# One of four score products computed twice in every unit of a sparse-attention kernel

## The chip, the core and the metric

The kernel runs on one core of a Trainium2 chip. The metric is the device time of one execution in microseconds (us); lower is better. The engines are named as in the profile: PE is TensorE (matrix products), PEld its weight loads, DVE is VectorE, ACT is ScalarE, POOL is GpSimd, SP is the engine that issues most transfers.

## What is computed

Three layers follow one another: a grouped convolution, an attention that picks its queries by sampled keys, and a mixture of experts. The change lies in the attention. Its part of the reference that matters here:

```python
Q, K, V = proj(Wq, bq), proj(Wk, bk), proj(Wv, bv)        # 16 sequences, 16 heads of 16, 1024 tokens
K_sample = K[:, :, sample_idx, :]                         # 512 sampled keys
scores_sample = einsum('bhsd,bhud->bhsu', Q, K_sample) / scale
M = scores_sample.max(axis=-1) - scores_sample.mean(axis=-1)
_, top_idx = top_k(M, u)                                  # the queries that get a full attention
```

The maximum over 512 sampled keys for each of 1024 tokens and 16 heads, for each of 16 sequences, is the bulk of the layer.

## The kernel before, in words

The work on a maximum is cut into **units**. A unit is one tile of 128 tokens and one pair of heads: 8 tiles by 8 pairs make 64 units for a sequence, and 16 sequences make 1024 units. The 512 keys are held in two halves of 256: the first half as it is, the second as its difference from the first. The maximum of a pair (a, b) is then a + relu(b - a).

Each unit goes through three engines. The function `units` stands in the program of each of them:

- PE (line 1543) makes four products of 128x128 weights (a tile of queries, `q_st`) with 256 columns (`k_st`): first two of part 1 (the differences, one for each head j of the pair) into one PSUM bank, then two of part 0 (the first half of the keys) into another bank. The tensor of these banks is `a_ps_sc`; it has two sets of two banks, used in turn by even and odd units. Before part 1 PE waits until ACT has read this set's bank two units earlier (`s_gain`), before part 0 until DVE has done so (`s_max`).
- ACT (line 1043) takes the relu of part 1 into `gain`, one instruction for both heads, after waiting for `g_pe`, and until DVE has finished the unit two before (`s_max`).
- DVE (line 1253) adds part 0 to `gain` and takes the maximum, one instruction for each head, each followed by a short read of the accumulator into `mx`. It waits for `s_gain` and `s_pe`.

PE's products of the units are written as two inner loops:

```python
for part, used, done in ((1, s_gain, g_pe), (0, s_max, s_pe)):
    ...
    for j in range(2):
        ins = pe.matmul(ps_sc[:, u % 2, part, HALF * j:HALF * j + HALF], ...)
    ins.then_inc(done, 1)
```

The first sequence's 64 units run alone, one after another. After that, a step of the outer loop, `body(k, left)`, handles several sequences at once: it picks the queries of sequence k (DVE's chain of `max`, `max_index`, `match_replace`), gathers them, attends with them in five chunks (lines 1568 to 1618) and spreads the rows back (line 1635); it makes keys and values for sequence k+1 (lines 1449 to 1451, `keys` and `values`); it prepares sequence k+2 (`turn_tokens`, `sampled_keys`, `queries`). In between, at fixed places, it computes the 64 units of sequence k+1. How many stand at each place is written out by hand in three tables, one for each of the engines: `PE_UNITS`, `ACT_UNITS` and `DVE_UNITS`. Each engine works its own program in order. There are 16 steps, 15 with units in them; below, a step is a stretch from one start of `turn_maxima` (line 1550) to the next.

The convolution ahead and the experts behind have no units.

Of the kernel before, what the change touches and what calls it, by code (L numbers as in the profile page):

```python
# [31 lines left out]
def later(b):  # L32
    return not isinstance(b, int) or b > 0
# [542 lines left out]
def attention_program(nc, xn_tok, t_tok, t2_tok, wq, wk, wv, wo, bq, bk, bv, bo, sample_idx,  # L576
# [6 lines left out]
    with ExitStack() as ctx:  # L583
# [858 lines left out]
        def _(pe):  # L1442
# [87 lines left out]
            def units(f, first, count):  # L1530

                for u in range(first, first + count):
                    n = UNITS * f + u
                    hp, i = u // TILES, u % TILES
                    s = hp % STACKS
                    if i == 0:
                        pe.wait_ge(stack_in[s], 16 * STACK_DMAS * (2 * f + hp // STACKS + 1))

                    for part, used, done in ((1, s_gain, g_pe), (0, s_max, s_pe)):
                        if later(f) or u >= 2:  # L1540
                            pe.wait_ge(used, n - 1)
                        for j in range(2):
                            ins = pe.matmul(ps_sc[:, u % 2, part, HALF * j:HALF * j + HALF], q_st[:, s, P * i:P * i + P],  # L1543
                                            k_st[:, s, j, HALF * part:HALF * part + HALF], start=True, stop=True)
                        ins.then_inc(done, 1)
# [92 lines left out]

            def body(k, left):
                some = placer(units, k + 1, PE_UNITS if left > 1 else None)  # L1640
                ready = [False]

# [92 lines left out]

            pe.wait_ge(mean_ok, 2)
            units(0, 0, UNITS)
            project_first(1)
            body(0, B)
# [1322 lines left out]
```

## Time and profile before

| | |
|---|---|
| time, median of three runs | 3504.11 us (3483.82 to 3508.71) |
| time of the profiled execution | 3487.57 us |
| its span, first to last instruction | 3485.8 us |
| mean granted TensorE clock | 0.908 of full speed |
| PE / PEld / DVE / ACT busy | 86% / 68% / 61% / 48% of the span |
| products of the units (line 1543) | 4096, from 356.2 to 2569.7 us |

The span is the part of the time that the trace covers; 1.8 us of the profiled execution's time lie around it. Busy time counts an engine as working from an instruction's start to its end, and products on PE overlap, so PE's busy share overstates how full it is.

### The profile page before, as it was taken

The page shows a single profiled execution, that of the slowest core. Times are in us where ns is not written, and L with a number is a line of the kernel's source. Part 1 is how long each engine was busy: PE and PEld are TensorE (multiplying, and loading weights), DVE is VectorE, ACT ScalarE, POOL GpSimd, SP SyncE. Part 2 cuts the span into 40 slices and gives each one's busy share as a digit, 9 for nine tenths or more (in the row PEclk, how much of TensorE's full clock was granted, in tenths as well). Part 3 has the DMA queues.
Part 4 walks back from the last instruction along what each step waited for, and adds up shares of the span by engine and source line. Part 5 has one row for each costly group of instructions (what it writes and reads, how often), then busy time and mean ns, then how long its engine had stood idle before and what let it go on. Part 6 is the DMA issues. An engine that isn't in the chain of part 4 may idle for free. (4 is left out here: it accounts for less than half of the span.)

```text
span 3485.8 us, 67315 instructions
## 1 busy us (share of the span) xinstructions
PE 2983.5 (86%) x20880; PEld 2387.1 (68%) x20880; DVE 2138.3 (61%) x7608; ACT 1671.6 (48%) x3061; POOL 677.1 (19%) x632
## 2 busy tenths in 40 slices
PE   7994888989888888888888988889856899967999
PEld 3443667767676676776767767677644788856888
DVE  4663777565776766667666576666752677653443
ACT  2663654444545545355453544545522666522443
POOL 4882020220202202112021120210210100032000
PEclk9997999888899998899888899889967899988999
DMA  5984443232433333324233233332312655334443
GB/s 157 284 256 146 110 108 96 85 90 70 103 93 92 89 86 83 103 82 99 77 81 101 84 89 86 83 102 66 92 56 68 215 172 175 116 108 96 166 142 109
DMA packets 275251, 393.57 MB, mean 113 GB/s; under 512 B 42961, under 2 KB 205921, under 8 KB 270945
## 3 DMA queue, kind: packets, MB, share of 16 engines
q1 hardware_dynamic: 264544, 367.15, 36.4%
q0 software_dynamic: 10496, 24.13, 2.9%
q8 instruction: 70, 1.15, 0.1%
q14 instruction: 141, 1.15, 0.1%
HBM read 149.75 MB, written 105.05 MB: 73 GB/s over the span
## 5 line engine op out<-in xcount | busy, mean ns | idle before, releaser
L1253 DVE CUSTOM_DVE_ANT_0 a_gain<-a_ps_sc,a_gain 128x256 f32<-128x256 f32 x2048 | 769.5, 421 | 341.9 <-ACT a_gain L1043 223.8
L1543 PE MATMUL a_ps_sc<-a_k_st,a_q_st 128*128 128x256 f32 x4096 | 815.0, 333 | 142.0 <-DVE a_mx L1253 113.4
L1043 ACT ACTIVATE a_gain<-a_ps_sc 128x512 f32<-128x512 f32 x1024 | 595.4, 599 | 508.8 <-PE a_ps_sc L1543 406.4
L1543 PEld LDWEIGHTS a_ps_sc<-a_k_st,a_q_st 128*128 128x128 f32 x4096 | 625.3, 211 | 287.5 <-DVE a_mx L1253 184.1
L913 POOL DMA_INDIRECT a_xr<-xn_tok,a_pick_row x80 | 77.7, 972 | 1699.3 <-DVE a_pick_row L1296 1605.2
L426 PE MATMUL f_ps_conv<-f_pad,f_w_all 32*32 32x512 f32 x4608 | 212.8, 630 | 10.9 <-DMA f_bias_t<-conv_b 9.1
L1610 PEld LDWEIGHTS a_ps_w<-a_probT,a_v_tok 128*128 128x128 f32 x1536 | 209.5, 219 | 15.6 <-issue 15.0
L1610 PE MATMUL a_ps_w<-a_probT,a_v_tok 128*128 128x128 f32 (+1 forms) x1536 | 215.9, 304 | 0.5 <-ACT a_probT L1074 0.5
L1588 PE MATMUL a_ps_w<-a_kT,a_q_bd 128*128 128x512 f32 (+1 forms) x384 | 195.1, 640 | 10.3 <-DVE a_q_bd L1306 7.1
L931 POOL TENSOR_SCALAR a_hot<-a_iota,a_pick_f 128x256 fp32r<-128x256 f32 (+1 forms) x160 | 180.7, 1144 | 1.4
L1253 DVE DVE_READ_ACCUMULATOR2_ANT a_mx<- 128x1 f32 x2048 | 169.1, 83 | 0.0
L1058 ACT ACTIVATE a_prob<-a_ps_w,a_mneg 128x1024 f32<-128x1024 f32 (+1 forms) x80 | 89.2, 1115 | 143.3 <-DVE a_mneg L1319 143.3
L1314 DVE TENSOR_REDUCE a_rmax<-a_ps_w 128x1 f32<-128x1024 f32 (+1 forms) x80 | 97.7, 1222 | 91.7 <-PE a_ps_w L1588 91.7
L1635 PE MATMUL a_ps_w<-a_d_hi,a_hot 128*128 128x256 f32 x640 | 150.1, 289 | 1.0 <-issue 1.0
L426 PEld LDWEIGHTS f_ps_conv<-f_pad,f_w_all 32*32 32x32 f32 x4608 | 83.5, 105 | 83.2 <-issue 74.1
L1635 PE MATMUL a_ps_w<-a_d_lo,a_hot 128*128 128x256 f32 x512 | 131.4, 288 | 0.0
L2863 DVE TENSOR_TENSOR s_act_f<-s_silu,s_ps_gu 128x512 f32<-128x512 f32 x64 | 44.0, 687 | 141.1 <-ACT s_silu L2800 141.1
L1635 PEld LDWEIGHTS a_ps_w<-a_d_hi,a_hot 128*128 128x128 f32 x640 | 120.6, 198 | 2.6 <-issue 2.6
L1588 PEld LDWEIGHTS a_ps_w<-a_kT,a_q_bd 128*128 128x128 f32 (+1 forms) x384 | 62.6, 179 | 80.4 <-issue 67.5
L2923 PE MATMUL s_ps_gu<-s_xT_hi,s_w_hi 128*128 128x512 f32 x256 | 104.7, 409 | 11.9 <-DVE s_xT_lo L2854 11.9
L2525 PE MATMUL r_ps_g<-r_x_hi,s_w_hi 128*128 128x512 f32 x256 | 106.3, 415 | 7.6 <-ACT r_w_down L2145 7.5
L1269 DVE MAX8 a_top<-a_m_work 16x8 f32<-16x1024 f32 x80 | 97.2, 1215 | 10.9 <-DVE a_row_next L1236 3.6
(275 smaller groups left out, 6563.1 us busy)
## 6 DMA issues: line engine op xcount, KB each, us to landing
a_q_st<-a_q_hi SPq DMA_DIRECT2D x256, 128.0 KB
a_q_st<-a_q_lo SPq DMA_DIRECT2D x256, 128.0 KB
f_xin<-x SPq DMA_DIRECT2D x32, 512.0 KB, 8.3
f_xres<-x SPq DMA_DIRECT2D x64, 256.0 KB, 4.7
t_tok<-f_t_sb SPq DMA_DIRECT2D x16, 1024.0 KB, 7.8
xn_tok<-f_xn_sb SPq DMA_DIRECT2D x16, 1024.0 KB, 4.5
a_xn<-xn_tok SPq DMA_DIRECT2D x16, 1024.0 KB, 6.0
a_k_st<-a_ks_hi SPq DMA_DIRECT2D x512, 32.0 KB
```

The costliest lines, as they stand in the source:

```text
L426: ins = pe.matmul(ps_conv[32 * j:32 * j + 32, q, :], w_all[32 * q:32 * q + 32, h, tap, :], pad[32 * q:32 * q + 32, s, h, y:y + HH, WIDE * ...
L931: pool.tensor_scalar(hot[0:n, a % 2, c, :], iota[0:n, :], pick_f[0:n, c:c + 1], -2.0 * P * a, ALU.subtract, ALU.is_equal).then_inc(hot_ok, 1)
L1043: act.activation(gain[:, u % 2].rearrange("p a s -> p (a s)"), ps_sc[:, u % 2, 1, :], ACT.Relu).then_inc(s_gain, 1)
L1253: ins = dve.tensor_tensor_reduce(gain[:, u % 2, j, :], ps_sc[:, u % 2, 0, HALF * j:HALF * j + HALF], gain[:, u % 2, j, :], 1.0, NEG, ALU.a ...
L1269: dve.max(top8[:, r, :], m_work[:, :]).then_inc(top_step, 1)
L1314: dve.tensor_reduce(rmax[0:n, c:c + 1], ps_w[0:n, 2:4, :].rearrange("p a f -> p (a f)"), AX.X, ALU.max).then_inc(rmax_ok, 1)
L1543: ins = pe.matmul(ps_sc[:, u % 2, part, HALF * j:HALF * j + HALF], q_st[:, s, P * i:P * i + P], k_st[:, s, j, HALF * part:HALF * part + HA ...
L1588: ins = pe.matmul(ps_w[0:n, 2 + y, :], q_bd[:, j, 0:n], kT[:, m, tok(y)], start=(j == 0), stop=(j == len(halves) - 1))
L1610: ins = pe.matmul(ps_w[:, 0, j * P:j * P + n], v_tok[:, i, P * m:P * m + P], probT[:, i, 0:n], start=(i == 0), stop=(i == TILES - 1))
L1635: ins = pe.matmul(ps_w[:, a, C * i:C * i + C], hot[:, a % 2, c, P * i:P * i + P], part[:, c, :], start=(c == 0 and part is d_hi), stop=(n ...
L2525: ins = pe.matmul(ps_g[:, HALF_RING[m], :], w[:, h, cols], x[:, h, :], start=(i == 0), stop=(i == len(passes) - 1))
L2923: ins = pe.matmul(ps_gu[:, g % 2, u, :], w[:, h, cols], x[:, h, at], start=(i == 0), stop=(i == len(passes) - 1))
```

## The change

In part 0 of every unit, the product of the first head (j = 0) is issued twice, with the same operands, into the same half of the same bank; then the product of the second head follows as before. Part 1 is not touched. A unit has five products instead of four, 5120 instead of 4096 in all, each with its weight load. No wait and no semaphore is added, and the order of all else is as it was.

```diff
@@ -1539,7 +1539,7 @@
                     for part, used, done in ((1, s_gain, g_pe), (0, s_max, s_pe)):
                         if later(f) or u >= 2:
                             pe.wait_ge(used, n - 1)
-                        for j in range(2):
+                        for j in (0, 1) if part else (0, 0, 1):
                             ins = pe.matmul(ps_sc[:, u % 2, part, HALF * j:HALF * j + HALF], q_st[:, s, P * i:P * i + P],
                                             k_st[:, s, j, HALF * part:HALF * part + HALF], start=True, stop=True)
                         ins.then_inc(done, 1)
```

## Rows read from the trace of the kernel before

**Rows 1.** The page: busy time, share of the span and instructions of each engine.
```profile
PE 2983.5 (86%) x20880; PEld 2387.1 (68%) x20880; DVE 2138.3 (61%) x7608; ACT 1671.6 (48%) x3061; POOL 677.1 (19%) x632
```

**Rows 2.** The page's costliest groups: busy, mean of one; idle before and its releaser.
```profile
L1253 DVE CUSTOM_DVE_ANT_0 a_gain<-a_ps_sc,a_gain 128x256 f32<-128x256 f32 x2048 | 769.5, 421 | 341.9 <-ACT a_gain L1043 223.8
L1543 PE MATMUL a_ps_sc<-a_k_st,a_q_st 128*128 128x256 f32 x4096 | 815.0, 333 | 142.0 <-DVE a_mx L1253 113.4
L1043 ACT ACTIVATE a_gain<-a_ps_sc 128x512 f32<-128x512 f32 x1024 | 595.4, 599 | 508.8 <-PE a_ps_sc L1543 406.4
L1543 PEld LDWEIGHTS a_ps_sc<-a_k_st,a_q_st 128*128 128x128 f32 x4096 | 625.3, 211 | 287.5 <-DVE a_mx L1253 184.1
```

**Rows 3.** Windows, one for a step: length, busy by engine, granted clock, DMA.
```profile
566.60:712.40 145.80, 126.59 (x717) 104.23 (x716) 96.87 (x359) 71.88 (x133) 24.19 (x23) 0.88 0.33 89
712.40:862.40 150.00, 129.37 (x718) 104.92 (x717) 96.83 (x359) 72.01 (x133) 24.16 (x23) 0.87 0.32 86
...
1002.90:1142.80 139.90, 119.24 (x718) 95.91 (x717) 96.56 (x359) 71.27 (x133) 24.18 (x23) 0.95 0.34 92
...
2153.30:2302.90 149.60, 129.08 (x718) 104.98 (x717) 96.64 (x359) 71.96 (x133) 24.18 (x23) 0.87 0.32 86
```

**Rows 4.** Windows of one step, four stretches: busy PE, PEld, DVE, ACT, POOL.
```profile
1166.00:1200.00 34.00, 25.11 (x124) 20.42 (x123) 24.04 (x96) 18.72 (x39) 15.19 (x15) 0.80 0.52 132
1200.00:1244.00 44.00, 39.89 (x251) 31.41 (x251) 29.68 (x133) 27.36 (x51) 9.01 (x9) 1.00 0.27 66
1244.00:1251.00 7.00, 5.09 (x31) 3.58 (x30) 4.60 (x23) 5.56 (x10) 0.00 (x0) 1.00 0.00 0
1251.00:1282.10 31.10, 28.98 (x199) 25.79 (x198) 20.36 (x80) 12.34 (x24) 0.00 (x0) 1.00 0.28 106
```

**Rows 5.** The same four stretches, line 1543 alone: busy PE, PEld.
```profile
1166.00:1200.00 34.00, 17.59 (x80) 14.34 (x80) 0.80 0.52 132
1200.00:1244.00 44.00, 20.34 (x107) 14.90 (x107) 1.00 0.27 66
1244.00:1251.00 7.00, 4.44 (x24) 3.04 (x23) 1.00 0.00 0
1251.00:1282.10 31.10, 7.62 (x48) 6.36 (x48) 1.00 0.28 106
```

**Rows 6.** Timeline of PE at two places: start, length, engine, line.
```profile
835.15 2.08 PE L1543 MATMUL a_ps_sc<-a_k_st,a_q_st 128*128 128x256 f32 x8
837.02 0.41 PE L1635 MATMUL a_ps_w<-a_d_hi,a_hot 128*128 128x256 f32 x1
...
1263.24 0.64 PE L1543 MATMUL a_ps_sc<-a_k_st,a_q_st 128*128 128x256 f32 x4
1263.71 0.28 PE L1635 MATMUL a_ps_w<-a_d_hi,a_hot 128*128 128x256 f32 x1
```

**Rows 7.** Timeline of the first sequence's units: [idle before <- releaser].
```profile
384.37 1.60 PE L1543 MATMUL a_ps_sc<-a_k_st,a_q_st 128*128 128x256 f32 x8 [0.30 <-DVE a_mx L1253]
...
385.27 0.60 ACT L1043 ACTIVATE a_gain<-a_ps_sc 128x512 f32<-128x512 f32 x1 [0.26 <-DVE a_mx L1253]
```

**Rows 8.** Timeline of PE late in two steps: [idle before <- releaser].
```profile
825.76 6.92 PE L1610 MATMUL a_ps_w<-a_probT,a_v_tok 128*128 128x64 f32 x32
...
1246.53 0.50 PE L1543 MATMUL a_ps_sc<-a_k_st,a_q_st 128*128 128x256 f32 x2 [0.59 <-DVE a_mx L1253]
1247.42 0.50 PE L1543 MATMUL a_ps_sc<-a_k_st,a_q_st 128*128 128x256 f32 x2 [0.38 <-ACT a_gain L1043]
1248.50 1.43 PE L1543 MATMUL a_ps_sc<-a_k_st,a_q_st 128*128 128x256 f32 x8 [0.58 <-DVE a_mx L1253]
...
1252.40 3.68 PE L1610 MATMUL a_ps_w<-a_probT,a_v_tok 128*128 128x64 f32 x32
```

**Rows 9.** Windows around a fall of the clock, and without one: busy by engine, clock.
```profile
817.00:821.40 4.40, 2.84 (x15) 1.78 (x13) 2.69 (x14) 3.50 (x7) 0.00 (x0) 1.00 0.00 0
821.40:838.50 17.10, 16.43 (x74) 14.45 (x73) 5.41 (x27) 4.46 (x9) 0.00 (x0) 0.50 0.24 95
```

## The prediction

> **What bounds the kernel now.** I read the page first, for the engine with the most work: PE is busy for 86% of the span, DVE for 61%, ACT for 48% [rows 1]. That alone settles nothing, as the change touches only the attention, and there PE, ACT and DVE pass each unit from hand to hand. The costliest groups show this: before its products of line 1543 PE stood idle for 142.0 us, most of it for DVE, while DVE stood idle for 341.9 us before its maxima, most of it for ACT, and ACT for 508.8 us, most of it for PE [rows 2]. Three engines that each wait for the next are a loop; the question is how much of the time PE is the one that ends last.
>
> So I cut the span into the 15 steps that hold units, and one step into stretches. Two things are to be seen. The steps do not last equally long: three are shown at 145.8, 150.0 and 149.6 us and one at 139.9, with the same instructions (717 or 718 products in each), and the long ones have a granted clock of 0.87 or 0.88, the short one 0.95 [rows 3]. By this table seven of the 15 steps are long, the first at 566.6 us and the last at 2153.3; the rest take 140.5 us or less. And within a step PE is nearly full from 1200 to 1244 us (39.9 of 44.0 us) and from 1251 to 1282 (29.0 of 31.1), but not from 1166 to 1200 (25.1 of 34.0, DVE 24.0, clock 0.80), where DVE picks queries, nor from 1244 to 1251 (5.1 of 7.0) [rows 4].
>
> **The price of one copy.** At the full clock four products of line 1543 take 0.47 us from the start of the first to the start of the next line, 1263.24 to 1263.71, so one costs 0.1175 us with its weight load. At half clock eight take 1.87 us, 835.15 to 837.02, so 0.234 us [rows 6]. The mean of 333 ns in the page's group is the length of an overlapped product and no price. That the copy has the weights of its neighbour saves nothing: before has one load for each of its 4096 products, though the four of a unit share their weights [rows 2].
>
> **What of it lies on the path.** The copy stands behind PE's wait for DVE and ahead of the signal to DVE, so it delays this unit's maximum and everything behind it in PE's order. Where PE next waits for something that its own delayed work did not set, the wait swallows it.
>
> *The first sequence, 64 units.* PE waits for DVE for each unit here. At 384.37 us PE goes on after DVE; the next relu starts at 385.27 and was released by DVE, not by PE [rows 7]. By then PE's four products, 0.47 us, have long been issued. The copies are hidden by this loop of ACT and DVE; I take 3 us, with bounds of 0 and all 64 copies, 7.5 us.
>
> *A step, by stretch* [rows 4, 5]. Products of line 1543, over four, give the units.
> - 1166 to 1200: 20 units. At a clock of 0.80, which is 60% at 2.4 GHz and 40% at 1.2, a copy costs 0.6 x 0.1175 + 0.4 x 0.234 = 0.164 us, so 3.3 us if all count. PE is idle for 8.9 us here and DVE nearly as busy as PE. I take half: 1.65.
> - 1200 to 1244: 26.75 units, 3.14 us if all count. PE's idle time is 4.1 us, and it lies in waits for a transposed row or a masked result that another engine made from PE's own work; the copies behind that work in PE's order are swallowed, those ahead of it are not. I take 65%: 2.05.
> - 1244 to 1251: 6 units, 0.7 us. Here PE waits 0.59, 0.38 and 0.58 us in a row for DVE, ACT and DVE [rows 8]. A third: 0.25.
> - 1251 to 1282: 12 units, 1.4 us; PE is full of work that doesn't depend on units. 85%: 1.2.
>
> Together 5.15 us a step, 77 us for 15 steps, 80 with the first sequence. The bounds: every copy counts, 3.3 + 3.14 + 0.7 + 1.4 = 8.5 a step, 128 us and 7.5, 136 in all; or the last stretch and a third of the second alone, 2.4 a step, 36 us.
>
> **What the clock gives back.** In a long step the clock falls at 821.4 us for 17.1 us, straight after 4.4 us in which PE had work for 2.84 us [rows 9]. This is the place of the waits of 0.59, 0.38 and 0.58 us [rows 8]. In the 17.1 us PE is full, so what falls there is paid: the 32 products of line 1610 take 6.92 us instead of 3.68 [rows 8]. The three long steps of rows 3 have a mean of 148.5, 8.6 us over the short one of 139.9, so that is the price of a long step. Each unit in the thin stretch now has five products for four, so PE works more in it, and fewer steps should fall. How many I can't read from before; between none (0 us) and all seven (60 us) I take three, 26 us, as the waits stay and the copies add only a quarter to the products between them.
> The Trainium skill (TensorE: Matmul & The Clock Gate, Part 1: The HAM clock gate) says that the throttled state is the default and that activity releases it. By that rule more products in a thin stretch speak against a slowdown of the full price; the falls after thin stretches agree with it.
>
> **The sum**, against the profiled execution's own time: 3487.57 + 80 - 26 = 3541.6, say 3542 us. That execution lies 16.5 us under the median of 3504.11, which is as much as two long steps; so 3542 is 1.6% over its own execution and 1.1% over the median. About 1% is what a measurement of this kernel can tell from no change.
>
> **The rivals.**
> 1. *PE ends last nearly everywhere and the clock gives nothing back.* For it: the loop of rows 2 is tight, so a path that is now just shorter than the longest will itself become the longest, and my shares may be low. Against it: PE's idle time in every stretch. With 100 us to 136 us and no gain: 3588 to 3624; with my 80 us alone, 3568.
> 2. *The copies lie in idle time.* PE is idle for 17.0 us of the four stretches of a step (116.1 less 99.1) and the copies need 8.5 at most [rows 4]. If only the lower bound is paid and the clock gives back two steps: 3487.6 + 36 - 17 = 3507, no change. Against it: idle time ahead of a copy can't take it in. The skill (Perfetto Trace Analysis, Identifying the Most-Contended Engine) says that matmul busy time misjudges PE's headroom and the share of weight loads is the better measure; by that PE would be 68% full, not 86%, and this rival gains. The stretch to 1244 has weight loads busy for 31.4 of 44.0 us.
> 3. *The clock wins: faster.* The thin stretches of each step, from 1166 to 1200 and at 1244, stay at 2.4 GHz because of the copies. All seven long steps become short, 60 us; and in the stretch at 0.80, where half-clock work fills 40% of 34.0 us, or 13.6 us, ending that would free up to half of it, 6.8 us, were PE alone; since DVE is busy for 24.0 of the 34.0, I price it at 3 us a step, 45. Then 3487.6 + 36 - 60 - 45 = 3419 with the low price of the copies and 3463 with mine. It decides when the clock returns more than the copies take, 5.15 us in every step; against it is that a wait for DVE's choice of queries, with no unit to put in, starts the first fall of a step.
> 4. *The copy is not executed*, or its weight load is dropped and it costs little: then 3504, no change. Against it, 4096 loads for 4096 products [rows 2].
>
> **How the numbers follow.** The forecast, a price near 80 us and a clock gain of 10 to 45 us, 3522 to 3565: 0.50. Rival 1, 3565 and up: 0.24. Rival 2, 3490 to 3522: 0.17. Rival 3: 0.07. Rival 4: 0.02. Over 1% slower than 3504 begins at 3539; of the forecast's own span a little over half lies above, 0.29, and all of rival 1: 0.53. Within 1%: the rest of the forecast, rivals 2 and 4: 0.41. Over 1% faster: rival 3 less a little, 0.06. The range of 3497 to 3595 leaves out rival 3, the lower tail of rival 2 and the upper half of rival 1, about 0.2.
>
> **What the profile after would show.** Line 1543 with 5120 products and 5120 loads, the products adding no new wait (if fewer loads, rival 4). Step lengths: short ones at about 145 us instead of 139.9 (a short step over 147 speaks for rival 1, under 143 for rival 2). Fewer than seven long steps in 15, with the half-clock stretch of 17.1 us gone from some of them; if seven or more are left, the clock term was wrong, and 26 us go back on. The first sequence's units take the same 75 us. In the stretch of choosing queries the clock stays near 0.80; if it is over 0.9, rival 3 is at work. Convolution and experts don't move.

## The result, and the profile after

The change made the kernel faster: 3445.52 us (median of four runs, 3439.37 to 3456.14) against 3493.97 for the kernel before in the same comparison. The ratio is 0.9845, interval 0.9806 to 0.9884. I had forecast 3542 us and a slowdown of about 1%; the time lies below my range. What happened is the first half of rival 3, to which I gave 0.07.

The profiled execution took 3443.13 us, span 3441.3 us, mean granted clock 0.946 (before 0.908). The page of the kernel after, engines and the groups of the units, which answer to [rows 1, 2]:

```profile
PE 2959.5 (86%) x21904; PEld 2413.9 (70%) x21904; DVE 2141.5 (62%) x7608; ACT 1675.7 (49%) x3061; POOL 675.8 (20%) x632
...
L1543 PE MATMUL a_ps_sc<-a_k_st,a_q_st 128*128 128x256 f32 x5120 | 885.6, 315 | 125.8 <-DVE a_mx L1253 103.4
...
L1543 PEld LDWEIGHTS a_ps_sc<-a_k_st,a_q_st 128*128 128x128 f32 x5120 | 722.4, 203 | 238.3 <-DVE a_mx L1253 158.8
```

All 1024 copies are there, each with its weight load, and yet PE's total busy time went down, from 2983.5 to 2959.5 us: work that used to run at half clock does so no longer. The steps show it. Windows, one for a step, of the kernel after (columns as in [rows 3]); the third is the longest of its 15 steps:

```profile
707.15:847.83 140.68, 120.67 (x782) 101.26 (x780) 96.94 (x359) 71.79 (x133) 24.17 (x23) 0.98 0.34 92
847.83:987.77 139.94, 119.98 (x781) 99.82 (x781) 97.01 (x359) 71.79 (x133) 24.17 (x23) 0.99 0.35 93
...
1270.92:1413.97 143.05, 123.50 (x782) 104.05 (x781) 97.01 (x359) 71.91 (x133) 24.17 (x23) 0.95 0.34 91
```

Before, seven steps of 15 lasted 145.8 to 150.0 us at a clock of 0.86 to 0.88. After, none does. The 15 steps together took 2140 us before (431.3 to 2571.4 us) and 2096 after (428.7 to 2525.1): 44 us less, nearly the whole difference of the spans, 44.5. What lies ahead of the steps became 2.6 us shorter, and what lies behind them 1.7 us longer (914.4 to 916.1).

One step is cut into five stretches, at the same places of the program each time: its start, the first line 1568 (gathered rows), the fourth chunk's line 1618, the last chunk's line 1610, the first line 1635 (spreading), its end. The third of the five is called the thin stretch below. Of the kernel before, a long step:

```profile
712.44:757.72 45.28, 35.90 (x204) 29.36 (x202) 35.63 (x96) 20.62 (x39) 6.13 (x6) 0.89 0.47 111
757.72:816.70 58.98, 51.51 (x297) 39.50 (x298) 36.42 (x161) 34.01 (x63) 18.04 (x17) 0.94 0.31 77
816.70:825.76 9.06, 7.40 (x36) 5.59 (x35) 5.17 (x27) 6.27 (x13) 0.00 (x0) 0.76 0.00 0
825.76:837.02 11.26, 10.69 (x45) 9.35 (x45) 2.44 (x12) 1.57 (x4) 0.00 (x0) 0.50 0.23 91
837.02:862.39 25.37, 23.82 (x141) 21.12 (x141) 17.13 (x65) 9.54 (x18) 0.00 (x0) 0.90 0.24 89
```

and a short one:

```profile
1142.77:1187.69 44.92, 36.56 (x204) 30.64 (x202) 35.37 (x95) 20.50 (x39) 6.14 (x6) 0.85 0.48 112
1187.69:1244.83 57.14, 49.55 (x296) 38.66 (x297) 36.59 (x163) 33.79 (x63) 18.06 (x17) 0.97 0.31 79
1244.83:1252.40 7.57, 5.67 (x37) 4.09 (x36) 5.03 (x26) 5.91 (x13) 0.00 (x0) 1.00 0.00 0
1252.40:1258.83 6.43, 5.86 (x46) 5.01 (x45) 2.45 (x11) 1.58 (x5) 0.00 (x0) 1.00 0.16 61
1258.83:1282.14 23.31, 21.76 (x142) 19.44 (x141) 17.17 (x65) 9.58 (x18) 0.00 (x0) 1.00 0.33 124
```

The same of the kernel after, a step of the usual kind:

```profile
847.83:892.59 44.76, 34.77 (x217) 28.56 (x217) 35.64 (x95) 20.53 (x39) 6.14 (x6) 0.96 0.47 110
892.59:949.60 57.01, 50.81 (x331) 40.95 (x331) 36.76 (x164) 34.12 (x63) 18.02 (x17) 1.00 0.32 83
949.60:957.51 7.91, 6.02 (x42) 4.79 (x41) 4.93 (x26) 5.90 (x12) 0.00 (x0) 1.00 0.00 0
957.51:964.06 6.55, 5.98 (x49) 5.30 (x47) 2.45 (x11) 1.57 (x4) 0.00 (x0) 1.00 0.17 66
964.06:987.77 23.71, 22.39 (x150) 20.22 (x149) 17.22 (x65) 9.67 (x18) 0.00 (x0) 1.00 0.33 122
```

Two things are to be read here. The long step loses most of its time in the last three stretches, 45.7 us against 37.3 in the short one, 8.4 of 10.6 us, and each of the three has a lower clock. And the copies cost little: against the short step the five stretches changed by -0.16, -0.13, +0.34, +0.12 and +0.40 us. In the first two the clock is higher, too, which may hide the price; in the last three, at the full clock in both, the copies cost 0.86 us, where the last 16 of the 64 units stand, 1.9 us if every copy counted. Over all 15 steps the last three stretches took 618.3 us before and 571.5 after, the first two 1521.8 and 1524.9: the gain is in the last three.

Why they cost so little shows in PE's timeline of the thin stretch of the kernel after, which answers to [rows 8]:

```profile
949.97 0.50 PE L1543 MATMUL a_ps_sc<-a_k_st,a_q_st 128*128 128x256 f32 x2
951.06 0.62 PE L1543 MATMUL a_ps_sc<-a_k_st,a_q_st 128*128 128x256 f32 x3 [0.59 <-DVE a_mx L1253]
952.18 0.50 PE L1543 MATMUL a_ps_sc<-a_k_st,a_q_st 128*128 128x256 f32 x2 [0.50 <-ACT a_gain L1043]
953.26 1.55 PE L1543 MATMUL a_ps_sc<-a_k_st,a_q_st 128*128 128x256 f32 x10 [0.58 <-DVE a_mx L1253]
955.03 0.62 PE L1543 MATMUL a_ps_sc<-a_k_st,a_q_st 128*128 128x256 f32 x3 [0.22 <-DVE a_mx L1253]
```

The row of before that follows the last one of [rows 8] on line 1543 is

```profile
1250.27 0.51 PE L1543 MATMUL a_ps_sc<-a_k_st,a_q_st 128*128 128x256 f32 x2 [0.34 <-DVE a_mx L1253]
```

The waits of before are all there, 0.59, 0.50 and 0.58 us for 0.59, 0.38 and 0.58. From the third of them to the next, PE starts at the same distance as before: 953.26 to 955.03 is 1.77 us, as 1248.50 to 1250.27 was, with ten products in it for eight, and the wait at the end shrank from 0.34 to 0.22 us. There the wait takes the copies in. From the first to the second it does not: 951.06 to 952.18 is 1.12 us where 1246.53 to 1247.42 was 0.89, and this is most of the 0.34 us by which the stretch grew.

### The profile page after: what moved, and what is told of

Read it like the earlier page. It is cut to its first block and busy times, and to the rows that moved or that the text cites. A ratio compares the mean times of both kernels' runs of the same rounds, so it can differ in the third digit from the quotient of the medians.

```text
span 3441.3 us, 69363 instructions
## 1 busy us (share of the span) xinstructions
PE 2959.5 (86%) x21904; PEld 2413.9 (70%) x21904; DVE 2141.5 (62%) x7608; ACT 1675.7 (49%) x3061; POOL 675.8 (20%) x632
## 5 line engine op out<-in xcount | busy, mean ns | idle before, releaser
L1543 PE MATMUL a_ps_sc<-a_k_st,a_q_st 128*128 128x256 f32 x5120 | 885.6, 315 | 125.8 <-DVE a_mx L1253 103.4
L1543 PEld LDWEIGHTS a_ps_sc<-a_k_st,a_q_st 128*128 128x128 f32 x5120 | 722.4, 203 | 238.3 <-DVE a_mx L1253 158.8
L1610 PEld LDWEIGHTS a_ps_w<-a_probT,a_v_tok 128*128 128x128 f32 x1536 | 183.4, 196 | 15.1 <-issue 14.4
L1588 PE MATMUL a_ps_w<-a_kT,a_q_bd 128*128 128x512 f32 (+1 forms) x384 | 184.2, 609 | 10.3 <-DVE a_q_bd L1306 7.1
L1610 PE MATMUL a_ps_w<-a_probT,a_v_tok 128*128 128x128 f32 (+1 forms) x1536 | 190.2, 280 | 0.5 <-ACT a_probT L1074 0.5
```

What stands on the lines that cost most here:

```text
L1588: ins = pe.matmul(ps_w[0:n, 2 + y, :], q_bd[:, j, 0:n], kT[:, m, tok(y)], start=(j == 0), stop=(j == len(halves) - 1))
L1610: ins = pe.matmul(ps_w[:, 0, j * P:j * P + n], v_tok[:, i, P * m:P * m + P], probT[:, i, 0:n], start=(i == 0), stop=(i == TILES - 1))
```

## The experiments

My theory after the result (A): the copies hold the clock where PE has little to do, above all in the thin stretch ahead of the last chunk, and most of them fit into idle time. Its rival (B): the clock has nothing to do with where the copies stand; any added time shifts the steps, and with that the falls. Units are counted within a sequence, 0 to 63; units 48 to 53 stand in the thin stretch, 46 and 47 just ahead of it. A fall is a time at the lower of the two clocks, 0.50 (1.2 GHz). The long falls, from the thin stretch through the last chunk, last 17.1 us in the kernel before; it has eight, one in each of the seven long steps and one in the last step, which has fewer products and so took only 131.8 us. The short falls of that kernel last 3.4 to 10.2 us. The kernel before was timed again in each comparison, with medians from 3484.74 to 3504.12 us, so what is compared from one to another is the ratio.

**Copies in the thin stretch alone.** The short diff against the change, here and below:

```diff
-for j in (0, 1) if part else (0, 0, 1):
+for j in (0, 0, 1) if not part and 46 <= u < 54 else (0, 1):
```

> Only units 46 to 53 of each sequence, those in and beside the thin stretch of a step, get the copy. Theory A (the copies keep PE busy enough in the thin stretch, so the 17 us falls of the clock stay away, and nearly all of the gain is this): the falls of 17 us go from seven or eight to two or fewer, long steps vanish, time 3425 to 3455. Theory B (any added work shifts the steps against the clock gate, or the gain is spread over all the small falls of a step): 0.9 us a step is too little to matter, long steps remain, time 3475 to 3500.

Measured: 3451.78 us against 3504.12, ratio 0.985, interval 0.9799 to 0.9902. An eighth of the copies gives the whole gain. No fall of 17 us is left; all steps but the first two and the last two take 140 to 146 us, the rest of the spread coming from short falls. Theory A held, B missed by 23 us at least.

**Copies everywhere else.**

```diff
-for j in (0, 1) if part else (0, 0, 1):
+for j in (0, 1) if part or 46 <= u < 54 else (0, 0, 1):
```

> All units but 46 to 53 get the copy. Theory A: the 17 us falls stay in about half of the steps, and the copies now show their cost of some 2 us a step, less what they save in the small falls: 3485 to 3520. Theory B: the time is that of the full change, 3440 to 3460.

Measured: 3500.82 us against 3504.12, ratio 0.9985, interval 0.9957 to 1.0013: no change. Seven eighths of the copies, and the long steps are back: in nine of 15 the last chunk ran at half clock. One of its steps, the 11.69 us after its thin stretch, and its stretch from gathered rows to the thin one (window by window, as above):

```profile
842.46:989.61 147.15, 127.47 (x774) 107.03 (x773) 96.91 (x359) 71.89 (x133) 24.19 (x23) 0.92 0.33 87
953.42:965.11 11.69, 11.12 (x47) 9.78 (x47) 2.86 (x14) 1.78 (x4) 0.00 (x0) 0.50 0.26 102
887.58:944.35 56.77, 50.58 (x328) 40.74 (x329) 36.54 (x161) 33.89 (x63) 18.05 (x17) 1.00 0.32 79
```

The fall stands where it stood before. That these copies don't show as a loss has its reason in the third row: at a clock of 1.00 the stretch with most units takes 56.77 us with its copies, in before's short step 57.14 us without them at 0.97. What they cost is paid by the short falls they prevent: the first two stretches of all 15 steps took 1521.6 us, for 1521.8 before.

**A narrow copy.** The copy is 32 columns wide, with the same weight load:

```diff
+if part == 0:
+    pe.matmul(ps_sc[:, u % 2, 0, 0:32], q_st[:, s, P * i:P * i + P], k_st[:, s, 0, 0:32], start=True, stop=True)
-for j in (0, 1) if part else (0, 0, 1):
+for j in range(2):
```

> In every unit the copy has 32 columns in place of 256, with the same weight load, so it takes PE about the time of its weight load, near the 0.1175 us of a full copy, but does little in the array. Theory A: the falls of 17 us stay, and the cost is that of the copies: 3490 to 3530. Theory B (the longer step is what moves the falls): 3440 to 3460, like the full change.

Measured: 3581.8 us against 3504.12, ratio 1.022, interval 1.0168 to 1.0272. The direction is A's, the size beyond what I gave: every one of the 15 steps now falls in the thin stretch, not half of them. A step of this kernel, and its 11.70 us after the thin stretch:

```profile
1176.68:1326.77 150.09, 132.61 (x781) 110.61 (x780) 96.91 (x359) 71.98 (x133) 24.20 (x23) 0.89 0.32 86
1289.12:1300.82 11.70, 11.13 (x48) 9.80 (x48) 2.44 (x12) 1.58 (x4) 0.00 (x0) 0.50 0.26 104
```

Eleven of its steps took 150.1 to 150.5 us, so a longer step doesn't by itself hold the clock. That steps of one length all fall may mean that rival B has a part of the truth, and how a step falls depends on how the one before ended; this was not tested.

**Narrow in the thin stretch alone.** All other units have the full copy:

```diff
+if part == 0:
+    cut = 32 if 46 <= u < 54 else HALF
+    pe.matmul(ps_sc[:, u % 2, 0, 0:cut], q_st[:, s, P * i:P * i + P], k_st[:, s, 0, 0:cut], start=True, stop=True)
-for j in (0, 1) if part else (0, 0, 1):
+for j in range(2):
```

> The full change with one difference: in units 46 to 53 the copy has 32 columns in place of 256. All counts of instructions and weight loads are those of the full change. If what holds the clock in the thin stretch is the work in the array: falls of 17 us in half of the steps or more, 3490 to 3530. If it is the length or the timing of the stretch: as the full change, 3440 to 3455.

Measured: 3511.2 us against 3498.83, ratio 1.0043, interval 1.0006 to 1.0079. With the instructions of the full change, one for one, and eight units of 64 different, the gain is gone and the half-clock stretch is back, in 12 of 15 steps of the profiled execution (3530.42 us, the longest of its ten):

```profile
1163.77:1311.47 147.70, 127.87 (x781) 107.74 (x780) 96.99 (x359) 71.90 (x133) 24.15 (x23) 0.92 0.32 87
1276.07:1287.76 11.69, 11.12 (x48) 9.78 (x47) 2.44 (x12) 1.57 (x4) 0.00 (x0) 0.50 0.26 102
```

The weight loads, the number of instructions and the order are the change's, and so is the timing up to the fall: in the step shown, the products after the thin stretch's first waits start at 1267.83, 1268.94 and 1270.02 us, 1.11 and 1.08 us apart, as they do 1.12 and 1.08 with full copies. In the steps that did not fall, the thin stretch takes as long as with full copies (7.91 us), and a narrow copy (line 1544 of this kernel) holds PE about as long as a full one, 0.13 us from its start to that of the next product (line 1547):

```profile
1711.87:1719.75 7.88, 5.98 (x42) 4.74 (x41) 4.94 (x26) 5.89 (x12) 0.00 (x0) 1.00 0.00 0
...
1716.22 0.28 PE L1544 MATMUL a_ps_sc<-a_k_st,a_q_st 128*128 128x32 f32 x1
1716.35 0.71 PE L1547 MATMUL a_ps_sc<-a_k_st,a_q_st 128*128 128x256 f32 x4
```

What differs is the number of columns of the copies, 32 for 256. This settles A against B for the falls of 17 us.

**Two copies in every unit**, to see the bare price:

```diff
-for j in (0, 1) if part else (0, 0, 1):
+for j in (0, 1) if part else (0, 0, 0, 1):
```

> Two copies in every unit, three products of head 0 in part 0. With the clock already held by one copy, the second shows the bare price. Theory A with copies mostly in idle time: 1.5 to 3 us a step over the change, 3465 to 3490, no falls of 17 us. If the copies cost the 5 us a step of my prediction: 3520 or more. If the second copy again lifts the clock in the small falls: 3435 to 3450.

Measured: 3490.91 us against 3504.12, ratio 0.9978, interval 0.9948 to 1.0008, just above the span I gave: the second copy takes away nearly all that the first had gained. There is no 17 us fall in it. Its step, in the five stretches:

```profile
860.16:905.67 45.51, 36.97 (x231) 31.21 (x230) 35.75 (x96) 20.38 (x39) 6.13 (x6) 0.92 0.46 108
905.67:964.59 58.92, 54.10 (x364) 44.80 (x365) 36.90 (x162) 34.41 (x63) 18.02 (x17) 1.00 0.32 80
964.59:972.86 8.27, 6.60 (x48) 5.53 (x47) 5.01 (x26) 5.77 (x12) 0.00 (x0) 1.00 0.00 0
972.86:979.66 6.80, 6.23 (x50) 5.55 (x49) 2.44 (x12) 1.57 (x4) 0.00 (x0) 1.00 0.21 80
979.66:1004.02 24.36, 23.22 (x159) 21.15 (x157) 17.15 (x65) 9.54 (x18) 0.00 (x0) 1.00 0.31 115
```

The last four stretches, at the full clock in both kernels, are longer by 1.91, 0.36, 0.25 and 0.65 us than with one copy, 3.2 us in all, where the first copy cost 0.86 us in the last three.

**Copies where PE is thinly used, none where it is dense.**

```diff
-for j in (0, 1) if part else (0, 0, 1):
+for j in (0, 0, 1) if not part and (u < 22 or 46 <= u < 54) else (0, 1):
```

> The copy only in units 0 to 21 and 46 to 53 of each sequence: those after the choice of queries, up to the first of the chunks, and those of the thin stretch. The 34 dense units of the full change have none. If the copies pay by holding the clock where PE is thinly used and cost where it is dense, this beats the full change by the price of the dense copies, 1 to 2 us a step: 3415 to 3435. If dense copies are free, as the copies outside the thin stretch were on balance, it is the full change again: 3440 to 3455.

Measured: 3431.81 us against 3498.83, ratio 0.9802, interval 0.9748 to 0.9857, inside what I gave if dense copies cost something.

**The same, with a second copy in units 48 to 51.**

```diff
-for j in (0, 1) if part else (0, 0, 1):
+for j in (0, 1) if part or 22 <= u < 46 or u >= 54 else (0, 0, 0, 1) if 48 <= u < 52 else (0, 0, 1):
```

> As the run before, with two copies in units 48 to 51, between the waits of the thin stretch. With two copies in all units no fall was left there, with one a few short ones. If the short ones are worth something: 3 to 10 us less than the run before, 3410 to 3430. If the second copy costs as much as it holds: the same as that run within 5 us.

Measured: 3432.36 us against 3498.83, ratio 0.9809, interval 0.9759 to 0.9859: the same as the run before. The second and the last of the five stretches of one step, both at the full clock:

```profile
887.78:944.28 56.50, 49.19 (x306) 38.52 (x307) 36.56 (x162) 33.99 (x63) 18.02 (x17) 1.00 0.31 80
...
958.75:982.05 23.30, 21.74 (x142) 19.43 (x141) 17.19 (x65) 9.56 (x18) 0.00 (x0) 1.00 0.33 125
```

Here is the price of a first copy in dense units, with the clock held in both: 57.01 less 56.50 is 0.51 us for the 24 units 22 to 45, and 23.71 less 23.30 is 0.41 us in the last stretch. At 0.1175 us each the 24 copies would be 2.8 us if all counted.

**The dense copies put back.**

```diff
-for j in (0, 1) if part else (0, 0, 1):
+for j in (0, 1) if part else (0, 0, 0, 1) if 48 <= u < 52 else (0, 0, 1):
```

> The full change with a second copy in units 48 to 51 alone: against the run with copies in units 0 to 21 and 46 to 53 and two in 48 to 51 (3432), it adds the 34 dense copies of a sequence, with the clock held in both. By the stretches measured so far (57.0 against 56.5 us up to the thin stretch, 23.7 against 23.3 in the last) the 34 copies cost about 1 us a step: 3440 to 3455. By my prediction's shares they would cost some 3 us a step: 3470 to 3480.

Measured: 3439.53 us against 3484.74, ratio 0.9843, interval 0.9775 to 0.9911. It lies just under the cheap case, and some 30 us below what my shares would have made of it. The interval overlaps that of the run without the dense copies (0.9809), so their price is read from the stretches above and not from the difference of the two times.

**Twice in the dense units.**

```diff
-for j in (0, 1) if part else (0, 0, 1):
+for j in (0, 1) if part else (0, 0, 0, 1) if 22 <= u < 46 or 48 <= u < 52 else (0, 0, 1) if u < 54 else (0, 1):
```

> Two copies in the 24 units 22 to 45 and in 48 to 51, one in 0 to 21 and in 46, 47, 52 and 53, none in the last ten. If a first copy is cheap because it fits into PE's short waits and a second no longer fits, the stretch up to the thin one takes 58.4 to 59 us at the full clock, against 57.0 with one copy and 56.5 with none, and the time is 3455 to 3475. If copies cost the same one after the other: 57.5 us and 3440 to 3450.

Measured: 3472.36 us against 3484.74, ratio 0.9952, interval 0.9919 to 0.9985. The stretch up to the thin one, in a step in which the clock held:

```profile
896.13:954.37 58.24, 53.08 (x355) 43.63 (x356) 36.88 (x164) 34.17 (x63) 18.06 (x17) 1.00 0.32 80
```

None, one and two copies in units 22 to 45 make it 56.50, 57.01 and 58.24 us: 0.51 us for the first, 1.23 for the second, a little less than I expected of the second. This fits a price that rises as PE's short waits fill. The time is at the upper end of what I gave for that, partly because short falls in the thin stretch came back: 14 of 15 steps have one there, two had in the run before. The products inside the thin stretch are the same in both runs, so what stands there does not alone decide on the short falls; why they came back was not tried.

## Why the prediction was wrong, point by point

**The price of one copy, 0.1175 us at the full clock.** Borne out: every copy has its own weight load, 5120 for 5120, and ten products of the kernel after take 1.19 us, from 973.87 to 975.06 us, 0.119 each.

**What of it lies on the path: the step that failed, with the next.** I took 5.15 us for a step, from shares of 50%, 65%, a third and 85%. At the held clock the 24 dense copies that I put at 65% cost 0.51 of 2.8 us, 18%. The last stretch, which I took as 85% because PE is full of work that doesn't depend on units, paid 0.40 us and the one ahead of it 0.12, of the 1.2 that I gave them together. I had looked at PE's busy share there and not for the wait that ends last. It was in the trace of before, in the last products of the units ahead of the end of the step (timeline of PE):

```profile
1272.35 1.11 PE L1543 MATMUL a_ps_sc<-a_k_st,a_q_st 128*128 128x256 f32 x8
...
1273.87 0.50 PE L1543 MATMUL a_ps_sc<-a_k_st,a_q_st 128*128 128x256 f32 x2 [0.41 <-ACT a_gain L1043]
1275.52 0.74 PE L1543 MATMUL a_ps_sc<-a_k_st,a_q_st 128*128 128x256 f32 x4 [1.14 <-DVE a_mx L1253]
```

What is added ahead of such waits is taken in by them: in the kernel after, with ten products ahead of it for eight, the wait that was 0.41 us is 0.18 us, and the starts keep their distances, 1.52 us and then 1.64 for 1.65:

```profile
977.86 1.34 PE L1543 MATMUL a_ps_sc<-a_k_st,a_q_st 128*128 128x256 f32 x10
979.38 0.50 PE L1543 MATMUL a_ps_sc<-a_k_st,a_q_st 128*128 128x256 f32 x2 [0.18 <-ACT a_gain L1043]
981.02 1.31 PE L1543 MATMUL a_ps_sc<-a_k_st,a_q_st 128*128 128x256 f32 x8 [1.14 <-DVE a_mx L1253]
```

My lower bound, 36 us, was this whole last stretch and a third of the second; at 0.52 and 0.51 us a step the two paid some 15 us, so it was no bound for them. The first sequence, which I put at 3 us, took 75.08 us before and 74.94 after: its copies don't show.

**What the clock gives back: the other half of the miss.** The mechanism and the place were right, the size was not. I took three of seven long steps, 26 us, since "the waits stay and the copies add only a quarter to the products between them". The waits did stay, and still all seven long steps went, 60 us by my own price of a long step, and with them the fall of the last step, which I had not counted. In the first two stretches the time at half clock went down too, from 235.5 us in all 15 steps to 129.7, which I gave nothing in the forecast. The quarter of added work was enough. Before, some steps fell there and some did not, with the same instructions; I read this as chance, and not as a sign that little would tip it. That reading is mine, after the result.

The Trainium skill (TensorE: Matmul & The Clock Gate, Part 1: The HAM clock gate) has activity release the throttle. By that rule I would have let more steps recover; the run with copies in the thin stretch alone, with no fall of 17 us left in it, agrees with it. With narrow copies there the falls stayed (ratio 1.0043), though PE was held about as long.

**The sum.** Of +80 - 26 us, the profiled executions show -44. By stretches, the last three lost 46.8 us in the 15 steps. The copies cost 0.86 us of them in each step, 13 in all, so the clock returned about 60 us there: a working from two terms, not a measurement of its own. The first two grew by 3.1 us, the price of their copies less what the clock gave back; of that price only the 0.51 us a step of the dense units, 8 us, is measured apart.

**The rivals.** Rival 1 (PE ends last nearly everywhere) falls for one copy; for a second copy it begins to be true, 3.2 us a step. Rival 2 (the copies lie in idle time) was nearer on the price, 36 us for my 80, and wrong about the clock, two steps for seven. Rival 3 was right in its sign and in the seven long steps. That its time, 3419 to 3463, holds the measured one is in part luck, as it priced the copies too high and added 45 us that did not come: its second half, a gain of 3 us a step in the stretch of choosing queries, did not come: 44.92 and 45.28 us became 44.76, with DVE busy for 35.6 of them, and over all 15 steps 659.2 became 664.2. Rival 4 is excluded by the counts. Of the signs I named, steps under 143 us, which were to speak for rival 2's price, came (all but one of 143.05); "a clock over 0.9 in the stretch of choosing queries" for rival 3 came too, 0.96 in the step shown, 0.92 in that stretch over all 15.

**What stays open.** Why one step falls and the next does not, with the same instructions, was not tried, nor why the short falls come and go; the runs show only that full copies in the thin stretch end the long falls and narrow ones don't.

## What to carry to other kernels

Before pricing added TensorE work, look for steps that are equal in instructions and unequal in length, and for the granted clock in each: in such a kernel a little work in the thin stretch just ahead of the fall can be worth more than it costs. Here it was (ratio 0.985 from an eighth of the copies), and the other seven eighths alone were worth nothing (0.9985). Price exposure by the wait that ends last in a stretch, not by an engine's busy share: the last stretch, in which TensorE is 93% busy, paid 0.40 us of the 0.94 that its eight copies need. The best version found keeps copies only where TensorE is thinly used (3431.81 us, ratio 0.9802); its interval overlaps that of the change (0.9845), so that it beats the change is likely and not shown.

## What the runs showed of the hardware that I had not expected

A redundant product can make a kernel faster: 128 copies of 256 columns (eight in each of 16 sequences) took 1.5% off 3504 us. The full change with these 128 narrowed to 32 columns took nothing off. After a fall the half clock lasted 17.1 us though PE was busy for 16.43 of them [rows 9], with the 32 products of line 1610 at 64 columns among others; in each of the eight long falls of before it ended within 1.5 us of the first product of line 1635. Whether one has to do with the other was not tried. And the spread of the runs of before, 3466 to 3523 us over all comparisons, is of the size of a few long steps of 8.6 us each; the four runs of the change spread over 17 us.
